# Four samples per product matmul and a four-step pipeline in a recommendation tower

**Profile.** One profiled execution on the slowest core, in us unless ns is written; L12 is line 12 of the kernel. 1 busy time (PEld: TensorE's weight loads), 2 busy tenths in 40 slices (PEclk: granted clock), 3 DMA queues, 4 the chain that ended last, 5 costly groups with the idle time before them and its releaser, 6 DMA issues.

```text
span 612.2 us, 15555 instructions
## 1 busy us (share of the span) xinstructions
PE 526.9 (86%) x6347; PEld 373.1 (61%) x6347; DVE 435.2 (71%) x807; ACT 259.3 (42%) x629; POOL 394.8 (64%) x420
## 2 busy tenths in 40 slices
PE   1356788888789999999999999999999999998886
PEld 1344565565466766766667676766667666755655
DVE  3396699688685797779877896779768986795110
ACT  1113255344343554354544554445444544544202
POOL 5777777777777777777777777777777777200000
PEclk9987799889899999999999999999999999999999
DMA  6911112121212131212212131313121212010100
GB/s 226 377 26 27 27 28 59 27 58 28 59 28 58 28 77 27 57 29 52 51 40 46 28 76 27 61 27 75 28 59 27 58 28 54 18 23 13 29 0 1
DMA packets 28567, 31.65 MB, mean 52 GB/s; under 512 B 9929, under 2 KB 20945, under 8 KB 28113
## 3 DMA queue, kind: packets, MB, share of 16 engines
q0 software_dynamic: 13312, 13.66, 10.5%
q1 hardware_dynamic: 15168, 16.99, 10.5%
q10 hardware_dynamic: 16, 0.01, 0.0%
HBM read 23.28 MB, written 0.01 MB: 38 GB/s over the span
## 4 chain that ended last, share of the span: by engine, by line
PE 55%; POOL 17%; issue 11%; ACT 8%; DVE 7%; DMA 2%; ACTq 0%; SPq 0%; POOLq 0%
POOL emb L262 17%; PE bank_h L391 12%; PE bank_m L414 10%; PE bank_u L358 9%; PE bank_y L369 5%; PE bank_m L442 5%; PE bank_z L379 4%; PE bank_t L334 3%; ACT zt L627 2%; ACT zbig L578 2%; DVE ssum L831 2%; PE bank_g L344 2%; DMA emb<-in_tables,ids 1%; PE bank_m L449 1%; ACT embt L551 1%
## 5 line engine op out<-in xcount | busy, mean ns | idle before, releaser
L262 POOL DMA_INDIRECT emb<-in_tables,ids x416 | 394.6, 949 | 130.4 <-issue 122.5
L391 PE MATMUL bank_h<-wz,zr 128*128 128x512 f32 x224 | 107.2, 610 | 0.6 <-ACT zt L627 0.6
L561 ACT COPY us<-bank_u 128x512 f32<-128x512 f32 x64 | 37.5, 585 | 165.4 <-PE bank_u L358 165.4
L831 DVE TENSOR_REDUCE ssum<-sq 128x32 f32<-128x1024 f32 x64 | 77.9, 1217 | 37.8 <-ACT sq L566 36.1
L358 PEld LDWEIGHTS bank_u<-mix_w,emb 128*128 128x128 f32 x512 | 83.3, 202 | 31.3 <-DVE emb L814 19.7
L358 PE MATMUL bank_u<-mix_w,emb 128*128 128x192 f32 (+4 forms) x512 | 88.6, 319 | 15.7 <-DVE emb L814 15.5
L825 DVE TENSOR_TENSOR tt<-bank_y,biasc 128x512 f32<-128x512 f32 x128 | 81.5, 678 | 0.0
L840 DVE TENSOR_TENSOR tt<-tt,bank_g 128x1024 f32<-128x1024 f32 x64 | 78.1, 1220 | 2.2
L369 PE MATMUL bank_y<-us,proj 64*128 64x512 f32 x256 | 73.5, 646 | 6.1 <-DVE tt L825 5.7
L566 ACT ACTIVATE sq<-tt 128x1024 f32<-128x1024 f32 x64 | 68.7, 1074 | 13.9 <-DVE tt L825 13.4
L379 PE MATMUL bank_z<-tt 128*32 128x34 f32 x4096 | 55.6, 199 | 15.5 <-ACT zbig L578 13.9
(11 more groups left out here) (107 smaller groups left out, 520.4 us busy)
## 6 DMA issues: line engine op xcount, KB each, us to landing
emb<-in_tables,ids POOLq DMA_INDIRECT x416, 2.4
zs<-zbig SPq DMA_DIRECT2D x64, 70.0 KB
zs<-zbig SPq DMA_DIRECT2D x64, 42.0 KB
dense<-in_dense SPq DMA_DIRECT2D x8, 256.0 KB, 4.8
wfull<-in_wfull SPq DMA_DIRECT2D x1, 2048.0 KB, 10.2
wz<-in_wrows SPq DMA_DIRECT2D x1, 1792.0 KB, 14.1
w<-in_w SPq DMA_DIRECT2D x1, 1280.0 KB, 10.5
w<-in_w SPq DMA_DIRECT2D x1, 512.0 KB, 11.3
```

Source lines behind the costliest of these rows:

```text
L262: pool.indirect_dma_start(emb[:, e, t, D * a:D * a + D], None, x_in["tables"], bass.IndirectOffsetOnAxis(ap=ids[:, col:col + 1], axis=0),) ...
L391: mm = pe.matmul(bank_h[:, :], zr[:, s, :], wz[:, s, :], start=(s == 0), stop=(s == SLOTS - 1))
L831: dve.tensor_reduce(ssum[:, h % 2, :], sq[:, :, :], AX.X, ALU.add).then_inc(ssum_ok, 1)
```

**Old kernel.**

| what | value |
|---|---|
| time, median of 3 runs | 613.34 us (611.79 to 613.8) |
| the profiled execution's own time | 613.95 us |
| its span | 612.2 us |
| TensorE matmuls busy | 526.9 us, 86% of the span, 6347 instructions |
| TensorE weight loads busy | 373.1 us, 6347 instructions |
| VectorE busy | 435.2 us, 71% |
| ScalarE busy | 259.3 us, 42% |
| GpSimd busy | 394.8 us, 64% |
| mean granted TensorE clock | 0.969 of full speed |

**Task.**

```python
e = stack([tbl_f[ids[:, f]] for f in range(26)], axis=1)      # (2048, 26, 64)
x = layer_norm(dense @ Wd.T, gd, bd)                          # (2048, 128)
y = layer_norm(einsum('bnd,ed->bne', e, Ws), gs, bs)
y = einsum('bne,pn->bep', y, Wsi)                             # 26 rows mixed to 32
y = layer_norm(y, gsi, bsi)
T = concatenate([x[:, None, :], swapaxes(y, 1, 2)], axis=1)   # (2048, 33, 128)
Z = einsum('bnd,bmd->bnm', T, T)                              # products of each sample's rows
z = layer_norm(Z[:, tril_i, tril_j] @ Wl.T, gl, bl) * mask    # 384 of 512 kept
h = concatenate([z, dense], axis=1)
h = relu(h @ W_top1 + b_top1)
h = relu(h @ W_top2 + b_top2)
return h @ W_top3                                             # (2048, 1)
```

**Patch.** Each product matmul takes four samples instead of one: 128 columns of weights (32 vectors of four samples) against 136 moving columns. It computes the products of all four samples with each other, a 128x136 block, of which the move to the next layout reads the four that belong to one sample. The layout of `tt` and `zbig` changes for that. A chunk's eight such matmuls run in three rounds over two banks. The second bank comes from `bank_m`, whose roles go to `bank_h` and `bank_t`. The lags become shorter, from 8 steps at the copy of the products to 4, so mixing follows the variances within one step, and TensorE's order in a step is new. `flat` runs in one piece. Gathers wait for `turned` in place of `grammed`. The last 256 samples go through the top layers in two halves.

```diff
-PIECES = ((0, 3), (3, 5), (5, 7))
+HALVES = ((0, 2), (2, 4)), ((4, 6), (6, 7)), ((7, 9), (9, 10)), ((10, 12), (12, 13))
+QUADS = ((0, 3), (3, 6), (6, 8))
...
-TURN_AT, GRAM_AT, SCALE_AT, MIX_AT, PROJ_AT, CHAIN_AT, PROD_AT, ZOUT_AT = 2, 3, 4, 4, 5, 6, 7, 8
-XCOL_AT, MOVE_AT, FLAT_AT, TURNZ_AT, GAINZ_AT = 6, 11, 13, 16, 17
-DENSEX_AT, TURNX_AT, SUMX_AT = 1, 2, 3
-TOP1_AT, TOP2_AT, TOP3_AT = (22, 23, 24), 28, 29
+TURN_AT, GRAM_AT, SCALE_AT, MIX_AT, PROJ_AT, CHAIN_AT, PROD_AT, ZOUT_AT = 1, 2, 2, 2, 3, 3, 4, 4
+XCOL_AT, SUMCOL_AT, MOVE_AT, FLAT_AT, TURNZ_AT = 2, 3, 8, 9, 11
+TOP1_AT, TOP2_AT, TOP3_AT = (16, 19), 20, 21
 LAST = NSUP - 1
-OPEN_AT, CLOSE_AT = 8 * LAST + 17, 8 * LAST + 21
-STEPS = CLOSE_AT + 4
+TAIL = 8 * LAST + 8
+LAST1_AT, LAST2_AT, LAST3_AT = (TAIL + 4, TAIL + 8), (TAIL + 6, TAIL + 9), (TAIL + 9, TAIL + 10)
+RELU1_AT, RELU2_AT = (TAIL + 5, TAIL + 8), (TAIL + 7, TAIL + 9)
+STEPS = TAIL + 12
...
-        tt = sb("tt", [P, 2, UNIT, ZC])
+        tt = sb("tt", [P, 2, UNIT // 4, ZC, 4])
...
-        bank_z = ps("bank_z")
-        bank_h, bank_m = ps("bank_h"), ps("bank_m")
-        last_banks = (bank_t, bank_u, bank_y[0], bank_y[1])
+        bank_z = [ps("bank_z0"), ps("bank_z1")]
+        bank_h = ps("bank_h")
+        last_banks = (bank_y[0], bank_y[1], bank_z[0], bank_z[1])
...
-                for c, (t0, t1) in enumerate(GROUPS):
-
+                for c in range(4):
                     after(pool, mixed, 4 * (u - EB) + min(c + 2, 4))
-                    after(pool, grammed, 4 * u + c - 3)
-                    for t in range(t0, t1):
-                        for a in range(2):
-                            col = 2 * TILES * u + 2 * t + a
-                            pool.indirect_dma_start(
-                                emb[:, e, t, D * a:D * a + D], None, x_in["tables"],
-                                bass.IndirectOffsetOnAxis(ap=ids[:, col:col + 1], axis=0),
-                            ).then_inc(emb_in[e][c], 16)
+                    after(pool, turned, 4 * u + c - 1)
+                    for part, (t0, t1) in enumerate(HALVES[c]):
...
-            def turn(u, k):
+            def turn(u, k, s):
                 e, (t0, t1) = u % EB, GROUPS[k]
                 pe.wait_ge(emb_in[e][k], 16 * 2 * (t1 - t0) * (u // EB + 1))
                 after(pe, embt_ok, 4 * u + k)
+                if unit(s, TURNZ_AT) is not None:
+                    pe.wait_ge(zt_ok, unit(s, TURNZ_AT) + 1)
+                if x_of(s, 1) is not None:
+                    pe.wait_ge(xs_ok, x_of(s, 1) + 1)
+                if x_of(s, 2) is not None:
+                    pe.wait_ge(sx_ok, x_of(s, 2) + 1)
+                if top_of(s, TOP3_AT) is not None:
+                    pe.wait_ge(y_out, top_of(s, TOP3_AT) + 1)
...
-                after(pe, t_ok, 4 * u + k + GRAM_AT - CHAIN_AT + 1)
-                after(pe, scaled, 4 * u + k + GRAM_AT - SCALE_AT + 1)
+                after(pe, scaled, 4 * u + k)
+                after(pe, t_ok, 4 * u + k - 1)
...
-            def products(u, h):
-                pe.wait_ge(t_ok, 4 * u + h + 1)
-                pe.wait_ge(xcol_ok, u + 1)
-                after(pe, zc_ok, 4 * u + h)
-                for g in range(2 * GRP // 4):
-                    for j in range(4):
-                        one = tt[:, u % 2, 2 * GRP * h + 4 * g + j, :]
-                        mm = pe.matmul(bank_z[PR * j:PR * j + PR, ZC * g:ZC * g + ZC], one[:, C0:ZC], one,
-                                       start=True, stop=True)
+            def products(u, h, i):
+                if i == 0:
+                    pe.wait_ge(t_ok, 4 * u + h + 1)
+                    pe.wait_ge(xcol_ok, u + 1)
+                at = 3 * (4 * u + h) + i
+                after(pe, zc_ok, at - 1)
+                q0, q1 = QUADS[i]
+                for q in range(q0, q1):
+                    o = 4 * ZC * (q - q0)
+                    quad = tt[:, u % 2, 8 * h + q, :, :].rearrange("p c j -> p (c j)")
+                    mm = pe.matmul(bank_z[at % 2][:, o:o + 4 * ZC], quad[:, 4 * C0:4 * ZC], quad,
+                                   start=True, stop=True)
                 mm.then_inc(z_done, 1)
-            def flat(u, piece):
-                s0, s1 = PIECES[piece]
-                if piece == 0:
-                    pe.wait_ge(zr_ok, u + 1)
-                    after(pe, zt_ok, u)
-                    if u == 0:
-                        pe.wait_ge(late_v, 5)
-                for s in range(s0, s1):
+            def flat(u):
+                pe.wait_ge(zr_ok, u + 1)
+                after(pe, zn_ok, u)
+                if u % 2 == 0:
+                    after(pe, h1_ok, u - 1)
+                else:
+                    after(pe, h2_ok, u // 2)
+                if u == 0:
+                    pe.wait_ge(late_v, 7)
+                for s in range(SLOTS):
                     mm = pe.matmul(bank_h[:, :], zr[:, s, :], wz[:, s, :],
                                    start=(s == 0), stop=(s == SLOTS - 1))
-                if s1 == SLOTS:
-                    mm.then_inc(flat_done, 1)
+                mm.then_inc(flat_done, 1)
...
+            def last1(a):
+                cols = slice(UNIT * a, UNIT * a + UNIT)
+                pe.wait_ge(zt_ok, NU - 1 + a)
+                if a == 0:
+                    pe.wait_ge(scaled, 4 * NU)
+                    pe.wait_ge(t_ok, 4 * NU)
                 for c in range(4):
-                    for t in range(3):
-                        mm = pe.matmul(last_banks[c][:, 0:SUP], w1[:, t, P * c:P * c + P], zt[:, t, :],
-                                       start=False, stop=(t == 2))
-                    mm.then_inc(last_done, 1)
+                    if a == 0:
+                        o, first = bank_g[:, UNIT * c:UNIT * c + UNIT], (3, 4)
+                    else:
+                        o, first = last_banks[c][:, 0:UNIT], ()
+                    for t in first + (0, 1, 2):
+                        rhs = zt[:, LAST % 2, t, cols] if t < 3 else dense[:, LAST % DB, t - 3, cols]
+                        mm = pe.matmul(o, w1[:, t, P * c:P * c + P], rhs, start=(t == 3), stop=(t == 2))
+                    if a == 1:
+                        mm.then_inc(last_done, 1)
+                if a == 0:
+                    mm.then_inc(top1_done, 1)
...
             for s in range(STEPS):
-                c = chunk(s, PROD_AT)
-                if c:
-                    products(*c)
                 c = chunk(s, PROJ_AT)
                 if c:
                     project(*c)
-                c = chunk(s, TURN_AT)
-                if c:
-                    turn(*c)
-                if s == OPEN_AT:
-                    top2(LAST - 1)
-                    open_last()
-                for piece in range(3):
-                    u = unit(s, FLAT_AT + piece)
-                    if u is not None:
-                        flat(u, piece)
-                    j = top1_of(s, piece)
-                    if j is not None:
-                        top1(j, piece)
-                if s == CLOSE_AT:
-                    close_last()
-                j = top3_of(s)
-                if j is not None:
-                    top3(j)
-                j = top2_of(s)
-                if j is not None and s != OPEN_AT:
-                    top2(j)
-                i = sup(s, DENSEX_AT)
-                if i is not None:
-                    dense_x(i)
-                i = sup(s, TURNX_AT)
-                if i is not None:
-                    turn_x(i)
-                i = sup(s, SUMX_AT)
-                if i is not None:
-                    sum_x(i)
+                c = chunk(s, GRAM_AT)
+                if c:
+                    gram(*c)
                 u = unit(s, TURNZ_AT)
                 if u is not None:
                     turn_z(u)
+                i = x_of(s, 1)
+                if i is not None:
+                    turn_x(i, s)
+                i = x_of(s, 2)
+                if i is not None:
+                    sum_x(i, s)
+                j = top_of(s, TOP3_AT)
+                if j is not None:
+                    top3(j)
+                pd = chunk(s, PROD_AT)
+                if pd:
+                    products(*pd, 0)
+                    products(*pd, 1)
+                    products(*pd, 2)
+                a = half_of(s, LAST1_AT)
+                if a is not None:
+                    last1(a)
+                if s == TAIL + 5:
+                    open_last()
+                u = unit(s, FLAT_AT)
+                if u is not None:
+                    flat(u)
+                for pair in range(2):
+                    j = top_of(s, TOP1_AT[pair])
+                    if j is not None:
+                        top1(j, pair)
+                j = top_of(s, TOP2_AT)
+                if j is not None:
+                    top2(j)
+                i = x_of(s, 0)
+                if i is not None:
+                    dense_x(i)
+                a = half_of(s, LAST2_AT)
+                if a is not None:
```

(177 more changed lines are left out.)

181 lines of the change are left out of this document (90 added, 91 removed).

**Effect.** Change in run time: +52.5%.

The changed kernel takes 936.78 us (935.27 to 938.42), the kernel before 614.09 us in the same session; the ratio is 1.525 (95% interval 1.521 to 1.529). The change makes the kernel 323 us slower. The profiled execution has a span of 935.1 us and a mean granted TensorE clock of 0.870, against 612.2 us and 0.969.

The account below looks back on a forecast made before the run. The prediction took TensorE and the gathers as both near their limit in mid-run, at about 8.1 us per chunk. It summed 613 + 74 (products) + 10 (waiting) - 30 (drain) to about 667 us, range 632 to 705.

Parts of the forecast that it names:

- The products: On TensorE: 16 larger instructions per chunk at 150 ns, 2.4 us for 0.88, adding 74 us over 64 chunks.
- slack taken up: On TensorE in mid-run: the added product work at best uses 0.37 us of idle time per chunk.
- The step that failed: At mixing, which waits within a step for VectorE and ScalarE: some slack stays, adding 10 us.
- The drain: After the last gather starts: shorter pipeline and top layers in halves take about 30 us off 87 us.
- The other side: Gathers set the pace until 526 us, drain shrinks to about 55 us: 580 us; faster by over 0.3% given 0.10.

**Why the prediction was wrong.**

The direction and the price of the new products were right, the price of the new schedule was not: 667 us was forecast and 937 measured.

**The products.** The prediction priced 16 larger instructions per chunk at 150 ns, 2.4 us in place of 0.88, and 74 us over the run. The instruction took 137 ns in the changed kernel, and the four-sample products alone, put into the kernel before with its long lags, made 695.1 us of 614.0: 81 us. This step held, in part by luck: the forecast was some 97 us of work less 24 us of slack taken up, and the run showed 70 us more of busy TensorE and 13 us more of idle time, so no slack was taken up. The old form was cheap: 64 instructions took 0.88 us per chunk, 14 ns each, a tenth of the new one's 137 ns for a quarter of the moving columns (34 against 136), though a single one lasted 199 ns, so many were under way at once. The Trainium skill, "TensorE: Matmul & The Clock Gate", Part 3: Packing small matmuls — row/col tiling, states that small matmuls placed in different parts of the array run concurrently. The trace agrees, by those 14 ns: the old products went to four places of 32 columns.

**The step that failed** is the sentence "Some slack stays, since mixing now waits within a step for VectorE and ScalarE, which run the whole variance chain meanwhile; I add 10 us". The term saw the right place and was mis-sized: the new schedule (short lags, TensorE's new order, `flat` in one piece, the drain in halves) with the old products put back took 829.6 us, 216 us more than before. The prediction counted TensorE's work and one wait, and did not follow the chain around a whole step. The lags of the change let projection, VectorE's bias, ScalarE's squares, VectorE's sum and scaling, and mixing fall into one step, and the next projection needs that mixing. Of these links mixing needs only the scaling; the squares and the sum are in the ring because they stand ahead of it in the queues. Such a ring cannot overlap with itself. In the trace one turn took 12.9 us from projection to projection, in 4.9 of which TensorE stood idle ahead of mixing; the kernel before spread the same stages over several steps and needed 8.1 us per chunk.

**The main cause** of the slowdown is this ring, made long by the order of work within the in-order queues of ScalarE and VectorE. Squares of another chunk (1.97 us) and their sum (1.22 us) stood ahead of the scaling that mixing waits for, and the copy that `flat` waits for stood last in ScalarE's step. TensorE waited 129.0 us for the first and 71.4 us for the second. Moving only these operations, with every instruction kept, took the changed kernel from 936.8 to 746.7 us; the copy's move alone gave 821.3 us, the other alone 843.2 us (one run each). So the order made 190 of the 323 us. About 52 us more than the products alone remain (746.7 against 695.1); there the next projection waits 42.5 us for a copy that stands behind the root of the same sum in ScalarE's queue, so some of that may be order too, which was not tried. With the old products and both moves the new schedule still cost 79 us (693.3 against 613.9), with 76.1 us of waiting for the scaling. How much of it is the price of having variance and mixing in one step, how much further order, and how much the uneven work of the steps, was not separated.

**The clock** was not in the sum at all. TensorE stood idle 5.0 us ahead of a `flat`, and the flat then ran at a granted 0.67 and took 9.3 us; in the kernel before 14 such instructions near its end took 6.2 us. Four groups that the change doesn't touch in size (flat, mixing, projection, transposes) were busy 77 us longer (139.8, 116.4, 84.1 and 44.1 us for 107.2, 88.6, 73.5 and 37.9), and flat went back to 98.7 us with both moves. With both moves TensorE was busy 622.9 us for 695.7 with the same instructions, at a mean granted clock of 0.952 for 0.870. So an idle TensorE cost more than the idle time. The Trainium skill, "TensorE: Matmul & The Clock Gate", Part 1: The HAM clock gate, states that the low clock is the default and that activity lifts it. The trace agrees: instructions of flat that took 592 ns at 2.4 GHz took up to 1223 ns behind the idle time, and at most 595 ns once the idle time was gone.

**The drain**, the time from the last gather's start to the end. The prediction took 30 us off it for shorter lags and for the halves. From the last product to the end it shrank from 48.0 to 36.1 us, but the chunks between last gather and last product got slower, so from the last gather it is 83.0 us against 87.6: 5 us. The halves were not tried alone.

**The other side**, that the gathers would go on setting the pace and a shorter drain would give 580 us, did not come near: they waited 344.6 us for TensorE. That is an effect of the slow steps, and shows nothing about the gathers' new wait for the transposes itself, which was not tried alone.

The sum that the runs give: products 81 us, new schedule 216 us, together 323 us, so 26 us come from the two meeting. Where the forecast had 74 us for the products and, for the schedule, 10 us of waiting less 30 us of drain, the runs showed 81 and 216 us, and 26 us that it did not have. A reading of these 26 us that was not tried by itself is that the product rounds, their copies and the slower squares lie in the ring of the new schedule, where they lay beside it in the other. With both moves the two do not add up that way: 79 and 81 us apart, 133 us together (746.7 against 613.9).

**What to carry to other kernels.**

When lags of a software pipeline are shortened, write down the ring that one step must go round (which stage of this step does the same stage of the next step need?) and add its durations across all engines, with everything that stands ahead of each link in its in-order queue; if the ring is longer than the busiest engine's work, it sets the pace, whatever the busy shares say (here 12.9 us a turn in a kernel in which no engine was busy for more than 74% of the span). On each engine, put first what another engine waits for in the same step, and last what only the next step needs. A shorter pipeline pays once, at the end; a longer step is paid in every one of the 64.

**What the runs showed of the hardware that was not expected.**

The squares in the kernel before (L566) and in the changed one (L622; duration min, median, max in ns, first and last start):

```profile
L566 ACT ACTIVATE sq<-tt x64: 1046/1064/1118, 46.5 to 559.2; 128x1024 f32<-128x1024 f32 x64
L622 ACT ACTIVATE sq<-tt x64: 1944/1963/2015, 34.9 to 890.2; 128x1024 f32<-128x1024 f32 x64
```

Over 128x1024 elements they took 1.06 us in the kernel before and in the changed kernel with the old layout put back (1064 and 1061 ns median). They took 1.96 us in the changed kernel, where successive results go to places 32 elements (128 bytes) apart, and 2.02 us in the kernel before with the four-sample products alone: the same operation, nearly twice the time. VectorE's bias addition, which reads its bank in a permuted order and writes neighbours, kept its time (686 for 678 ns). The Trainium skill, "SBUF — State Buffer", Specifications (TRN2), states that each access that crosses to a new 16-byte line pays a penalty. The trace agrees for the squares. By the kernels' text only their writing became scattered, for both read runs of neighbouring elements; no run changed the one without the other.
